# Edge attention of a graph network: batches written out, and the softmax chain spread over five ticks

## The diff under test

The function that repeats the batches writes all 27 passes out on each of the four engines that it serves. The steps of the softmax chain, all in ticks 0 to 2 of a batch before, lie in ticks 0 to 4; each of TensorE's steps comes half a tick or more ahead of the VectorE step that reads it. A pair is weighed 13 ticks after it was scored, instead of 11, and the sums and additions follow by two ticks as well. No arithmetic is changed.

```diff
-ADD_LAG = 2 * (PAIRS + 4)
+ADD_LAG = 2 * (PAIRS + 6)
...
 def by_batches(eng, body):
 
-    body(0, 0, 0)
-    body(1, 1, 0)
-    with eng.Fori(1, BATCHES // 2) as k:
-        body(2 * k, 0, k)
-        body(2 * k + 1, 1, k)
-    for i in range(BATCHES - 1, BATCHES + 2):
+    for i in range(BATCHES + 2):
         body(i, i % 2, i // 2)
...
-    WEIGH = PAIRS + 2
+    WEIGH = PAIRS + 4
     SUM, ADD = WEIGH + 1, WEIGH + 2
...
-                    if (p, spot) == (0, 0):
+                    if (p, spot) == (0, 1):
                         pe.wait_ge(soft, dve + 2)
                         pe.transpose(score_ps, masked, c.ident[0:P, 0:P]).then_inc(soft_mm, 1)
-                    if (p, spot) == (0, 1):
+                    if (p, spot) == (0, 3):
                         pe.wait_ge(soft, dve + 3)
...
-                        if p == 1:
+                        if p == 2:
                             act.wait_ge(soft, N_DVE * b + 15)
                             act.activation(kept, drop, ACT.Exp, scale=some(c.no_start, b, 1)).then_inc(soft_act, 1)
+                        if p == 3:
                             act.wait_ge(soft, N_DVE * b + 18)
...
-                    if (p, spot) == (0, 1):
+                    if (p, spot) == (0, 2):
                         v.wait_ge(soft_mm, mm + 1)
                         do(v.tensor_tensor_scan(fwd, start, score_ps, -BIG, ALU.add, ALU.max))
-                    if (p, spot) == (0, 2):
+                    if (p, spot) == (1, 0):
                         v.wait_ge(soft_mm, mm + 2)
...
```

More of the change, by code:

```diff
@@ L903, in softmax_step @@
                         mm.then_inc(soft_mm, 1)
-                    if (p, spot) == (0, 2):
+                    if (p, spot) == (1, 1):
                         pe.wait_ge(soft, dve + 8)
@@ L907, in softmax_step @@
                         pe.transpose(cols_ps[:, 0:1], in_f, c.ident[0:1, 0:1]).then_inc(soft_mm, 1)
-                    if (p, spot) == (0, 3):
+                    if (p, spot) == (1, 3):
                         pe.wait_ge(soft, dve + 11)
                         pe.transpose(rows_ps[:, 3 * CH:4 * CH], bwd[:, 0:1], c.ident[0:CH, 0:CH]).then_inc(soft_mm, 1)
-                    if (p, spot) == (1, 0):
+                    if (p, spot) == (2, 1):
                         pe.wait_ge(soft, dve + 14)
@@ L914, in softmax_step @@
                         pe.transpose(cols_ps[:, 1:2], in_b, c.ident[0:1, 0:1]).then_inc(soft_mm, 1)
-                    if (p, spot) == (1, 1):
+                    if (p, spot) == (2, 3):
                         pe.wait_ge(soft, dve + 17)
                         pe.transpose(max_ps, bwd, c.ident[0:CH, 0:CH]).then_inc(soft_mm, 1)
-                    if (p, spot) == (2, 1):
+                    if (p, spot) == (3, 3):
                         pe.wait_ge(soft, dve + 20)
@@ L1076, in softmax_step @@
                         do(v.tensor_copy(in_f.rearrange("p (h r) -> p h r", h=HEADS), by_head[:, :, 0:BATCH]))
-                    if (p, spot) == (0, 3):
+                    if (p, spot) == (1, 2):
                         v.wait_ge(soft_mm, mm + 3)
@@ L1081, in softmax_step @@
                         do(v.tensor_tensor_scan(bwd[:, ::-1], end[:, ::-1], fwd[:, ::-1], -BIG, ALU.add, ALU.max))
-                    if (p, spot) == (1, 0):
+                    if (p, spot) == (2, 0):
                         v.wait_ge(soft_mm, mm + 4)
@@ L1090, in softmax_step @@
                                            ALU.subtract))
-                    if (p, spot) == (1, 1):
+                    if (p, spot) == (2, 2):
                         v.wait_ge(soft_mm, mm + 5)
@@ L1094, in softmax_step @@
                         do(v.tensor_tensor_scan(bwd[:, ::-1], end[:, ::-1], fwd[:, ::-1], carry[:, 1:2], ALU.add, ALU.max))
-                    if (p, spot) == (1, 2):
+                    if (p, spot) == (3, 0):
                         v.wait_ge(soft_mm, mm + 6)
                         do(v.tensor_tensor(gap, masked, max_ps, ALU.subtract))
-                    if (p, spot) == (2, 0):
+                    if (p, spot) == (3, 2):
                         do(v.tensor_scalar(first_hot, c.iota[0:1, 0:P], some(c.dloc[0:1, :], b * BATCH, 1), None, ALU.is_equal))
@@ L1101, in softmax_step @@
                         do(v.tensor_scalar(kept1, kept, -1.0, None, ALU.add))
-                    if (p, spot) == (2, 2):
+                    if (p, spot) == (4, 0):
                         v.wait_ge(soft_mm, mm + 7)
```

## The computation

```python
q_att = jnp.einsum('nhd,rhde->rnhe', q, relation_att)
v_msg = jnp.einsum('nhd,rhde->rnhe', v, relation_msg)
attn_score = jnp.sum(q_att[etype, col_idx] * k[row_idx], axis=-1)
score = attn_score * (relation_pri[etype] / SQRT_DK)
m = jax.ops.segment_max(score, col_idx, num_segments=n)
ex = jnp.exp(score - m[col_idx])
denom = jax.ops.segment_sum(ex, col_idx, num_segments=n)
alpha = ex / denom[col_idx]
agg = jax.ops.segment_sum(alpha[..., None] * v_msg[etype, row_idx], col_idx, num_segments=n)
```

## The kernel as it stood

| what | before |
|---|---|
| median of 3 runs | 6697.21 us (6693.29 to 6702.34) |
| profiled execution, its own time | 6714.59 us |
| its span in the profile | 6712.5 us |
| first and last score product of the attention (L1011) start | 1322.8 and 2288.1 us |
| gathers of key and value rows (L826) | 450, 1212 ns median each, landing 5.8 us median, the last starts at 2262.1 us |
| GpSimd's wait for a free place in the ring, 1400 to 2200 us | 269.5 us |

### Its profile

How to read it: one execution, slowest core, us unless ns; L and a number is a source line. 1 busy time by engine, 2 the same in 40 slices (tenths; PEclk the granted TensorE clock), 3 DMA queues, 4 the chain that set the end, 5 groups by cost and what they waited for, 6 DMA issues and landing times. The chain is left out here.

```text
span 6712.5 us, 116095 instructions
## 1 busy us (share of the span) xinstructions
PE 4809.3 (72%) x23510; PEld 3539.0 (53%) x23511; DVE 3513.1 (52%) x8354; ACT 1748.0 (26%) x4826; POOL 2312.9 (34%) x1849
## 2 busy tenths in 40 slices
PE   3588799666666659835995299477787777877775
PEld 1233499633333344434884145366666666666664
DVE  4566533377777740051221400676666776666675
ACT  2233211145444400111221001233322333223331
POOL 1000000255555200012000200388845888188870
PEclk9855699877777779977997599798898888988887
DMA  2222333455555303106995231254434555245441
GB/s 97 99 83 84 94 117 117 138 147 127 134 134 136 83 31 136 83 6 187 262 260 166 64 135 78 78 118 117 117 88 107 118 119 119 75 117 119 116 114 57
DMA packets 693923, 768.11 MB, mean 114 GB/s; under 512 B 402774, under 2 KB 559154, under 8 KB 690607
## 3 DMA queue, kind: packets, MB, share of 16 engines
q1 hardware_dynamic: 413805, 469.70, 23.0%
q0 software_dynamic: 276800, 293.32, 17.8%
q10 hardware_dynamic: 3130, 3.20, 0.1%
HBM read 625.48 MB, written 138.39 MB: 114 GB/s over the span
## 5 line engine op out<-in xcount | busy, mean ns | idle before, releaser
L2022 POOL DMA_INDIRECT rel_got<-x_table,tile_src x1275 | 1598.6, 1254 | 1184.0 <-POOLq L2377 537.5
L2084 PE MATMUL banks<-rel_hot,rel_msg 125*128 125x150 f32 x5880 | 1216.7, 336 | 320.4 <-ACT rel_msg L2056 319.0
L2084 PEld LDWEIGHTS banks<-rel_hot,rel_msg 125*128 125x128 f32 x5880 | 976.9, 222 | 418.5 <-DVE acc L2112 308.3
L826 POOL DMA_INDIRECT kv_rows<-kv_table,kv_idx x450 | 546.3, 1214 | 1439.4 <-issue 1120.9
L2056 ACT ACTIVATE rel_msg<-rel_prod 125x256 f32<-125x256 f32 x1470 | 612.0, 417 | 1403.1 <-DVE rel_prod L2125 1370.9
L2112 DVE TENSOR_TENSOR acc<-acc,banks 128x300 f32 x1470 | 684.4, 466 | 247.3 <-PE banks L2084 232.3
L2125 DVE TENSOR_TENSOR rel_prod<-rel_got,banks 125x256 f32<-125x256 f32 x1470 | 607.5, 414 | 370.8 <-issue 195.2
L2069 PE MATMUL banks<-ew_parts,rel_attr 99*125 99x256 bf16 x1470 | 469.6, 319 | 305.1 <-DMA rel_attr<-attr_parts 302.5
L1351 PE MATMUL banks<-sum_adj,nodes 125*128 125x500 f32 (+1 forms) x1400 | 560.6, 561 | 166.4 <-DMA sum_adj<-adj 166.3
L1351 PEld LDWEIGHTS banks<-sum_adj,nodes 125*128 125x128 f32 x1400 | 253.7, 194 | 473.7 <-issue 291.7
L957 ACT ACTIVATE nodes<-kv_rows,nodes 125x64 f32<-125x64 f32 x1800 | 454.0, 334 | 119.2 <-PE banks L887 118.0
(11 more groups left out here) (384 smaller groups left out, 6690.1 us busy)
## 6 DMA issues: line engine op xcount, KB each, us to landing
w<-in_w SPq DMA_DIRECT2D x226, 512.0 KB
sum_adj<-adj SPq DMA_DIRECT2D x24, 3173.8 KB
rel_attr<-attr_parts SPq DMA_DIRECT2D x1470, 46.9 KB, 2.9
kv_table<-stage SPq DMA_DIRECT2D x25, 2000.0 KB
adj<-adj_stage SPq DMA_DIRECT2D x125, 317.4 KB
rel_got<-x_table,tile_src POOLq DMA_INDIRECT x1275, 4.2
attr_parts<-nodes SPq DMA_DIRECT2D x10, 1992.2 KB
xr<-row_table SPq DMA_DIRECT2D x113, 125.0 KB
```

The lines of the kernel that those rows point to most:

```text
L826: pool.indirect_dma_start(kv[:, s % KVRING, :], None, c.kv_table, bass.IndirectOffsetOnAxis(c.kv_idx[:, s:s + 1], 0))\
L2022: pool.indirect_dma_start(got[:, t % TRING, :], None, table, bass.IndirectOffsetOnAxis(c.tile_src[:, t:t + 1], 0))\
L2084: mm = pe.matmul(c.ps[6 + r % 2][:, k * COLS:(k + 1) * COLS], msg[:, r % BUFS, k * 128:(k + 1) * 128], hot[:, r, :], start=True, stop=True)
```

## Timing with the edit

Change in run time: -1.7%.

The kernel with the change takes 6586.25 us (median of 4 runs, 6570.92 to 6590.54) against 6699.45 us before (4 runs, 6693.29 to 6702.34): a ratio of 0.9828, 95% interval 0.981 to 0.9846, 113 us less.

A forecast was written before the change was run, and what follows sets the result against it. VectorE was taken to carry the most work in the attention, so its standing still counts. 6697 us less 79 (loop) and 47 (chain), plus 4 (later end), gives 6575 us; predicted 6572 us, range 6530 to 6612.

The forecast's parts named there:

- the loop's returns: In the attention loop, VectorE waits 7.75 us at batches opening with a return; straight code should remove about 79 us.
- the spread of the softmax chain: Half a tick or more between TensorE's and VectorE's chain steps should remove about 47 of 50 us of VectorE waits.
- The strongest way to slower: Straight code arrives too slowly under full DMA load; every batch pays 7.75 us, about 6766 us; chance of slower 0.04.
- The later end: At the attention's end, messages weighed two ticks later make the last batch end some 4 us later.
- The shorter lead of the gathers: Gathers' lead falls from seven pairs to five, about 15 us; two gathers land in 5.8 us, so that holds.

## Looking back

### Why the prediction came out, and which of its steps failed

**The sum was near, with two of its terms wrong by the same amount.** Forecast were 6572 us (6530 to 6612; its own sum reads 6575 us, and no row gives the 3 us between), measured 6586.25 us, against 6699.45 us before. The forecast took 79 us for the loop's returns and 47 us for the spread of the softmax chain. Measured in the attention, VectorE's loop alone is worth 125 us, and the spread, once that loop is gone, 2 to 6 us. That the two errors cancel is luck.

**The main cause is VectorE's loop, written out.** With VectorE alone written out, the other engines still looping and the chain as before, the kernel took 6601.5 us against 6713.63 us, a ratio of 0.9831; the whole change has 0.9828. The attention falls by 124.9 us that way, by 126.9 us with the whole change. With the other three engines written out instead it falls by 20.2 us.

**The stops at the returns: right in cause and size.** VectorE stood 6.7 to 8.2 us at each of ten returns, while TensorE and ScalarE went on 0.3 us after their branches. Before the first product of a batch VectorE lost 84.1 us over 20 batches; at the 0.36 us that VectorE's straight code still takes (7.6 us over 21 starts) 7 us of it stay, so 77 us were the stops. With the returns gone but the indices still from a register the attention fell by 85.8 us, and four returns instead of ten, of 7.2 to 8.6 us each, gave 51 us. The trace of before also shows what each stop ends with: one packet of the kind "instruction", 8192 bytes, starts 4.6 to 5.8 us behind each of the ten branches, and VectorE's first register operation comes 1.6 to 1.8 us after its end (one stop has a second such packet). In the stop from 1533.86 to 1540.92 us it is the only one (packets, MB, share of the 16 DMA engines):

```profile
q14 instruction: 1, 0.01, 0.3%
```

So VectorE most likely waits there for its own instructions; no run changed the fetch itself. The Trainium skill's page "Runtime: NRT & Kernel Launch", section "Instruction fetch mechanics", says that instructions are fetched ahead in order, and that a taken branch to a target outside the two blocks at hand waits for a fetch; it gives room for 512 instructions on most engines and 2048 on TensorE. The trace agrees on which engine pays: a round of 486 instructions, though under 512, stops VectorE for 7 us, VectorE's loops of at most 99 instructions elsewhere in this kernel return in under 0.4 us, and TensorE returns in 0.3 us even in a round of 1098.

**Straight code under full DMA load does not stall.** The strongest way to slower was that each batch would pay the stop. After the change each batch from the third on starts after 0.33 to 0.71 us of idle time.

**The step that failed: the spread's 47 us, since the waits inside the chain were put down to the order of the chain.** The forecast held that VectorE and TensorE answer each other too closely, and that half a tick between the steps takes most of 2 us a batch away. (Half a tick lies between VectorE's own steps; TensorE's step stands a quarter of a tick ahead of the VectorE step that reads it.) With the loop kept the spread does take 44.8 us out of the attention. But VectorE's standing still falls by only 26.6 us of that, from 223.0 to 196.3 us; the rest is shorter busy time, most of it of one compare that met GpSimd's gathers less often, so that the match with the forecast is luck as well.

Most of the other waits came with the loop: an index that is computed from a register has to be worked out behind the chain's wait, 0.25 us at the longest of the three places before a one-hot compare and 0.14 us before the masking. TensorE's answers come later as well, in part at a granted clock of 0.50; why its clock falls in some batches and not in others is open. VectorE in straight code with indices still from a register took 912.0 us in the attention, with constant indices 872.9 us. Of these 39 us VectorE's standing still is 32.5 us (136.9 against 104.4), the register arithmetic and what follows from it; 6.6 us are busy time, again by that compare (431 against 385 ns in the mean).

So the two edits in part cure the same waits. VectorE's straight code takes 118.6 us of its standing still, the spread alone 26.6 us, both together 124.0 us: 21.2 us would be counted twice. So of the spread's 44.8 us 18.2 are busy time, not saved again beside straight code (VectorE is busy 768.5 us with that alone and 771.9 us with both), 21.2 are waits that the straight code takes away too, and 5.4 are left. The forecast left the register arithmetic out of the loop's term and gave the spread what belongs to the loop. It undervalued the first and overvalued the second by some 45 us each, and the errors cancelled.

**The later end: right.** From the last product to the last addition 35.9 us pass instead of 32.5 us; 4 us were forecast. The shorter lead of the gathers did no harm: in the stretch VectorE waits for no gather.

**What stays open.** The timed gain is 113 us, that of the profiled executions 124 us; the profiled execution of before, 6714.59 us, lies 15 us above the median of its four runs, but later runs of the same kernel have medians of 6706.7 to 6713.63 us, so this is within its spread. What passes in the 4.6 to 5.8 us between the branch and the instruction packet is not shown.

### What to carry to other kernels

A wait that ends with "issue" right behind a loop's branch is the price of that branch: look which engine has it, and count its instructions in a round, before writing out the loop on all of them; here VectorE alone was enough. Writing a loop out also turns indices from registers into constants, which took away short waits in this chain of dependent steps, so a schedule that hides those waits and the straight code can be worth less together than the sum of both. Try the two apart before adding them up, and split each gain into standing still and busy time: here 18 of the spread's 45 us were not the waits that it was meant to hide, but shorter busy time.

### What the runs showed of the hardware

A VectorE instruction can take twice as long while GpSimd issues a gather. Timeline of before, gathers and the compare against the destination rows:

```profile
1563.42 1.21 POOL L826 DMA_INDIRECT kv_rows<-kv_table,kv_idx  x1 [0.30 <-issue]
1563.46 0.34 DVE L1000 TENSOR_SCALAR nodes<-dst_rows,part 125x250 f32<-125x250 bf16 x1
...
1566.46 1.21 POOL L826 DMA_INDIRECT kv_rows<-kv_table,kv_idx  x1 [0.30 <-issue]
1567.05 0.70 DVE L1000 TENSOR_SCALAR nodes<-dst_rows,part 125x250 f32<-125x250 bf16 x1
```

The compare that starts 0.04 us into a gather takes 0.34 us, the one that starts 0.59 us into it 0.70 us. In this trace all compares that start in the first 0.45 us of a gather take 0.34 to 0.35 us, and the 84 that start 0.55 to 0.85 us into one take 0.47 to 0.72 us. Two gathers with their gaps take 3.04 us (1566.46 - 1563.42), about a tick, which may be why a kernel meets them often or seldom: over all 225 compares the mean is 442 ns before and 447 ns after, but 385 ns with VectorE alone written out and 380 ns with the spread alone. Over 225 compares that is up to 14 us, as large as several of the effects looked for. The Trainium skill's page "GPSIMD Engine Reference", section "Specifications", says that GpSimd shares its SBUF interfaces with some of VectorE's instructions; the trace shows the longer compares inside gathers, and no run here shows which interface it is.

In the kernel with four batches to a round ScalarE's round has 394 instructions, and its first register operation comes 2.6 to 2.9 us behind the branch instead of 0.3 us; ScalarE's next work waited for TensorE by then, so it cost nothing that shows.
